# DMA transposes for the f16 operands and biases on TensorE in a two-block graph network kernel

## The diff under test

- The normalised h (three times) and o are split in their natural layout, the high half by ACT and the low half by DVE, and one DMA transpose (issued by SyncE, as those of the probabilities) turns both halves into the operand tile. The float32 transposes of h and o on TensorE go.
- The biases of block 0 come into PSUM by one more f16 matmul for each of the six products, on a group of 32 rows. POOL's addition of the self bias goes, and the left and right values become scaled copies by ACT instead of DVE operations with a bias.
- Low halves of the probabilities of groups 2 and 3 are made by DVE, those of 0 and 1 by POOL as before.
- x is loaded a second time for the residual, and the adjacency a second time for the scores.
- The pipeline has one more stage (t-5), and the order of all engines and the assignment of PSUM banks are new. Three pairs of graphs ahead of the loop become four, two behind it three.

The core of the diff:

```diff
+        h_split = [sb(f"h_split{s}", [128, 2, D], F16) for s in range(3)]
+        hT = [sb(f"hT{s}", [128, 2, C, 128], F16) for s in range(3)]
+        hT_hi, hT_lo = [hT[s][:, 0] for s in range(3)], [hT[s][:, 1] for s in range(3)]
...
+            def load_x_again(g):
+
+                i = 2 * g.pair + g.parity
+                if g.back(2).begun():
+                    sp.wait_ge(res_step[0], g.back(2).done())
+                sp.dma_start(x_res[:, g.parity, :], x[bass.ds(i, 1), :, :].rearrange("a n d -> n (a d)")
+                             ).then_inc(x_res_loaded[g.parity], 16)
+
+            def load_adj_again(g):
+
+                i = 2 * g.pair + g.parity
+                if g.back(2).begun():
+                    sp.wait_ge(adj_scaled, g.back(2).done())
+                sp.dma_start(adj_late[:, g.parity, :], adj[bass.ds(i, 1), :, :].rearrange("a n m -> n (a m)")
+                             ).then_inc(adj_late_loaded[g.parity], 16)
...
+            def turn_h(s, read_last, g):
+                ready = sp.to_reg(g.done()) if g.in_loop() else g.done()
+                if g.back(1).begun():
+                    read = sp.to_reg(g.back(1).done()) if g.in_loop() else g.back(1).done()
+                    sp.wait_ge(consts_made, 12)
+                    sp.wait_ge(read_last, read)
+                else:
+                    sp.wait_ge(consts_made, 12)
+                sp.wait_ge(hT_lo_made[s], ready)
+                sp.dma_start_transpose(hT[s][:, :, :, :].rearrange("p a c n -> p (a c) n"),
+                                       h_split[s][:, :, :].rearrange("p a d -> p (a d)")).then_inc(h_turned[s], 16)
...
+                if g1.exists():
+                    load_adj_again(g1)
+                if g3.exists():
+                    turn_h(2, v_done, g3)
+                if g5.exists():
+                    turn_o(g5)
+                if t.exists():
+                    turn_h(0, val_done[0][SELF], t)
+                if g4.exists():
+                    turn_probs(0, g4)
+                    turn_probs(2, g4)
+                if g1.exists():
+                    turn_h(1, val_done[1][SELF], g1)
+                if g4.exists():
+                    turn_probs(3, g4)
+                    turn_probs(1, g4)
+                if g5.exists():
+                    store(g5)
+                if g2.exists():
+                    load_x_again(g2)
...
-            def self_bias(l, g):
-                pool.wait_ge(self_copied[l], g.done())
-                if g.back(1).begun():
-                    pool.wait_ge(ctx_made[l], g.back(1).done())
-                pool.tensor_tensor(self_val[l][:, :], self_raw[l][:, :], bd[:, l, SELF, :],
-                                   ALU.add).then_inc(self_made[l], 1)
...
+            def h_hi_of(s, made, g):
+
+                act.wait_ge(made, g.done())
+                if g.back(1).begun():
+                    act.wait_ge(h_turned[s], g.back(1).turned())
+                act.activation(h_split[s][:, 0, :], h_nat[s][:, :], ACT.Relu).then_inc(hT_hi_made[s], 1)
...
+            def side_values(l, side, g):
+
+                w = (LEFT, RIGHT)[side]
+                act.wait_ge(val_done[l][w], g.done())
+                if g.back(1).begun():
+                    act.wait_ge(ctx_done[l], g.back(1).done())
+                act.activation(val[l][:, side, 0:D], val_ps[l][w][:, 0:D], ACT.Copy,
+                               scale=VAL_SCALE).then_inc(val_made[l][side], 1)
...
+            def h_lo_of(s, g):
 
                 dve.wait_ge(hT_hi_made[s], g.done())
-                dve.scalar_tensor_tensor(hT_lo[s][:, :, :], t_ps[s].rearrange("p (c n) -> p c n", c=C), 0.0,
-                                         hT_hi[s][:, :, :], ALU.max, ALU.subtract).then_inc(hT_lo_made[s], 1)
-
-
-
-
-
-
+                if g.back(1).begun():
+                    dve.wait_ge(h_turned[s], g.back(1).turned())
+                dve.scalar_tensor_tensor(h_split[s][:, 1, :], h_nat[s][:, :], 0.0, h_split[s][:, 0, :],
+                                         ALU.max, ALU.subtract).then_inc(hT_lo_made[s], 1)
...
+            def probs_lo(r, g):
+
+                dve.wait_ge(prob_hi_made[r], g.done())
+                if g.back(1).begun():
+                    dve.wait_ge(probs_turned[r], g.back(1).turned())
+                dve.tensor_tensor(prob_hl[:, r, 1], prob[:, r], prob_hl[:, r, 0],
+                                  ALU.subtract).then_inc(prob_lo_made[r], 1)
...
+                if g1.exists():
+                    digcn_scale(0, g1)
+                if g2.exists():
+                    total_squared(1, g2)
+                if g1.exists():
+                    shift(0, g1)
+                    h_lo_of(1, g1)
+                if g3.exists():
...
-            def transposes(s, made, g):
-
-                pe.wait_ge(made, g.done())
-                for c in range(C):
-                    ins = pe.transpose(t_ps[s][:, c * 128:(c + 1) * 128], h_nat[s][:, c * 128:(c + 1) * 128], ident[:, :])
-                ins.then_inc(tr_done[s], 1)
...
+            def value_biases(l, g):
+
+                if g.first():
+                    pe.wait_ge(bias_ready, 16 * 3)
+                for w in range(3):
+                    rows = slice(32 * w, 32 * (w + 1))
+                    pe.matmul(val_ps[l][w][:, 0:D], bias_one[rows, :], bias_hi[rows, l, :], start=True, stop=False)
```

More of the change, by code:

```diff
@@ L257, in two_gnn_blocks @@
         squares_made = [sem(f"squares_made{l}") for l in range(L)]
+        h_turned = [sem(f"h_turned{s}") for s in range(3)]
         hT_hi_made = [sem(f"hT_hi_made{s}") for s in range(3)]
@@ L290, in run_pipeline @@
         def run_pipeline(eng, step):
-            first, last = 3, B // 2
+            first, last = 4, B // 2
             for pair in range(first):
@@ L299, in run_pipeline @@
                     step(Graph(pair, parity, B - 1))
-            for pair in range(last, last + 2):
+            for pair in range(last, last + 3):
                 for parity in range(2):
@@ L309, in load_x @@
                 if g.back(2).begun():
-                    sp.wait_ge(res_step[0], g.back(2).done())
+                    sp.wait_ge(ln0_step[3], g.back(2).done())
                 sp.dma_start(x_in[:, g.parity, :], x[bass.ds(i, 1), :, :].rearrange("a n d -> n (a d)")
@@ L339, in turn_probs, with turn_o @@
                                        prob_hl[:, r].rearrange("p a c m -> p (a c m)")).then_inc(probs_turned[r], 16)
+            def turn_o(g):
+                ready = sp.to_reg(g.done()) if g.in_loop() else g.done()
+                if g.back(1).begun():
+                    read = sp.to_reg(g.back(1).done()) if g.in_loop() else g.back(1).done()
+                    sp.wait_ge(consts_made, 12)
+                    sp.wait_ge(wo_done, read)
+                else:
+                    sp.wait_ge(consts_made, 12)
+                sp.wait_ge(oT_lo_made, ready)
+                sp.dma_start_transpose(oT[:, :, :, :].rearrange("p a c n -> p (a c) n"),
+                                       o_split[:, :, :].rearrange("p a d -> p (a d)")).then_inc(o_turned, 16)
             load_x(Graph(0, 0, B - 1))
@@ L357, in step @@
             def step(t):
-                g1, g2, g3, g4 = t.back(1), t.back(2), t.back(3), t.back(4)
+                g1, g2, g3, g4, g5 = t.back(1), t.back(2), t.back(3), t.back(4), t.back(5)
                 if t.exists():
@@ L445, in step @@
                 if g3.exists():
+                    rstd_of(3, g3, res_step[3])
+                if t.exists():
+                    rstd_of(0, t, ln0_step[2])
+                if g4.exists():
+                    probs_lo(0, g4)
+                if g1.exists():
+                    rstd_of(1, g1, ctx_var_made[0])
+                if g2.exists():
+                    rstd_of(2, g2, ctx_var_made[1])
+                if g4.exists():
+                    probs_lo(1, g4)
+                if t.exists():
+                    diagonal_adj(t)
+                if g3.exists():
                     residual_and_bias(g3)
+                if g4.exists():
+                    v_lo_of(g4)
                 if g2.exists():
                     scale_adj(g2)
[L449 to L471, removed]
             pool.wait_ge(bias_bounds_made, len(spread))
@@ L544, in self_copy @@
                 if g.back(1).begun():
-                    act.wait_ge(self_made[l], g.back(1).done())
-                act.activation(self_raw[l][:, :], val_ps[l][SELF][:, 0:D], ACT.Copy,
+                    act.wait_ge(ctx_made[l], g.back(1).done())
+                act.activation(self_val[l][:, :], val_ps[l][SELF][:, 0:D], ACT.Copy,
                                scale=VAL_SCALE).then_inc(self_copied[l], 1)
+            def side_values(l, side, g):
[5 more added lines that the diff above has]
+                               scale=VAL_SCALE).then_inc(val_made[l][side], 1)
             def qk_hi(n, g):
@@ L562, in probs_hi, with o_hi_of @@
```

(201 more changed lines are left out.)

414 lines of the change are left out of this document (137 added, 277 removed).

## What the kernel has to compute

```python
def layer(h, params):                       # block 0, two layers (l = 0, 1)
    u = jnp.einsum('bid,bjd->bij', h, h) / temper
    delta = jax.nn.softmax(u, axis=-1) * adjacency_matrix
    attn = delta / (jnp.sum(delta, axis=-1, keepdims=True) + 1e-10)
    hl, hs, hr = h @ wl.T + b_l, h @ ws.T + b_s, h @ wr.T + b_r
    ctx = attn*upper @ hl + diag(attn)[..., None] * hs + attn*lower @ hr
    return jax.nn.relu((ctx - mean) / jnp.sqrt(var + LN_EPS) * g + beta)

# block 1: 12 heads of 32, the adjacency as a bias of the scores
q, k, v = x @ Wq.T, x @ Wk.T, x @ Wv.T + bv
a = softmax(q @ k.T * SCALE + encoding_bias)   # per head, with a mask for rows that are all zero
out = concat_heads(a @ v) @ Wo.T + bo
```

## Where the time went without the edit

| what | value |
|---|---|
| time, median of 3 (lowest to highest) | 3041.59 us (3039.66 to 3046.52) |
| profiled execution, its own time | 3024.52 us |
| its span | 3022.8 us |
| granted TensorE clock, mean | 0.992 |
| PE busy | 2824.5 us, 93% |
| DVE busy | 2753.5 us, 91% |
| ACT busy | 1965.4 us, 65% |
| POOL busy | 1394.7 us, 46% |
| DMA, share of 16 engines | 24.2% |

### One profiled run, no edit

How to read it: one execution, slowest core, us unless ns; L and a number is a source line. 1 busy time by engine, 2 the same in 40 slices (tenths; PEclk the granted TensorE clock), 3 DMA queues, 4 the chain that set the end, 5 groups by cost and what they waited for, 6 DMA issues and landing times. The chain is left out here.

```text
span 3022.8 us, 95931 instructions
## 1 busy us (share of the span) xinstructions
PE 2824.5 (93%) x30464; PEld 1967.8 (65%) x30464; DVE 2753.5 (91%) x10706; ACT 1965.4 (65%) x7307; POOL 1394.7 (46%) x1809
## 2 busy tenths in 40 slices
PE   0899999999999999999999999999999999999996
PEld 0566666666666666666666666666666666666664
DVE  7699999999999999999999999999999999999995
ACT  1366666666666666666666666666666666666665
POOL 0244444444444444444444444444454444444443
PEclk9999999999999999999999999999999999999997
DMA  3122222222222222222222222222222222222222
GB/s 117 19 55 53 57 56 52 57 56 52 60 53 52 60 53 54 58 53 55 59 53 53 60 52 53 60 50 55 60 53 54 58 53 54 58 53 55 57 53 53
DMA packets 471375, 168.12 MB, mean 56 GB/s; under 512 B 416816, under 2 KB 471344, under 8 KB 471344
## 3 DMA queue, kind: packets, MB, share of 16 engines
q1 hardware_dynamic: 470624, 167.73, 24.2%
q10 hardware_dynamic: 720, 0.01, 0.0%
HBM read 41.83 MB, written 25.17 MB: 22 GB/s over the span
## 5 line engine op out<-in xcount | busy, mean ns | idle before, releaser
L1070 PE MATMUL bank<-wd_hi,hT_hi 128*128 128x384 f16 x2304 | 753.4, 327 | 0.0
L1071 PE MATMUL bank<-wd_lo,hT_hi 128*128 128x384 f16 x2304 | 753.2, 327 | 0.0
L1072 PE MATMUL bank<-wd_hi,hT_lo 128*128 128x384 f16 x2304 | 753.0, 327 | 0.0
L538 ACT ACTIVATE score_junk<-score_neg 128x128 f32<-128x128 f32 x1536 | 452.7, 297 | 248.0 <-DVE top_neg L839 247.5
L528 ACT ACTIVATE prob<-score_neg,shifted_top 128x128 f32<-128x128 f32 x1536 | 499.5, 389 | 94.7 <-DVE shifted_top L780 94.7
L433 POOL TENSOR_TENSOR prob_hl<-prob,prob_hl 128x384 f16<-128x384 f32 x512 | 497.9, 973 | 118.4 <-ACT prob_hl L562 118.4
L398 POOL TENSOR_TENSOR rstd<-var,half_neg 128x1 f32<-128x1 f32 x512 | 312.8, 611 | 348.3 <-DVE var L796 267.3
L839 DVE CUSTOM_DVE_ANT_0 score_neg<-bank,adj_s,scl 128x128 f32<-128x128 f32 x1536 | 438.5, 346 | 1.2 <-issue 1.1
L1070 PE MATMUL bank<-hT_hi,wm_hi 128*128 128x128 f16 x2304 | 395.7, 220 | 2.5 <-DVE hT_lo L686 2.5
L1071 PE MATMUL bank<-hT_lo,wm_hi 128*128 128x128 f16 x2304 | 395.7, 220 | 0.0
L1072 PE MATMUL bank<-hT_hi,wm_lo 128*128 128x128 f16 x2304 | 395.6, 220 | 0.0
(11 more groups left out here) (155 smaller groups left out, 7650.7 us busy)
## 6 DMA issues: line engine op xcount, KB each, us to landing
x_in<-in_x SPq DMA_DIRECT2D x128, 192.0 KB, 2.4
out<-out_sb SPq DMA_DIRECT2D x128, 192.0 KB, 1.9
adj_in<-in_adj SPq DMA_DIRECT2D x128, 64.0 KB, 1.8
pT<-prob_hl SPq DMA_TRANSPOSE x512, 2.7
wd_raw<-in_w_digcn SPq DMA_DIRECT2D x6, 576.0 KB, 7.9
wm_raw<-in_w_mha SPq DMA_DIRECT2D x4, 576.0 KB, 11.0
bd<-in_b_digcn SPq DMA_DIRECT2D x6, 192.0 KB, 8.5
lnw<-in_ln_w SPq DMA_DIRECT2D x2, 192.0 KB, 8.1
```

The lines of the kernel that those rows point to most:

```text
L538: ins = act.activation(score_junk[:, r, c, :], score_neg[:, r, c, :], ACT.Copy, accum_out=score_sum[:, r, c:c + 1])
L1070: pe.matmul(out_ap, a_hi, b_hi, start=first, stop=False)
L1071: pe.matmul(out_ap, a_hi, b_lo, start=False, stop=False)
L1072: return pe.matmul(out_ap, a_lo, b_hi, start=False, stop=last)
```

## Measured

New time over old: 0.9256, so faster.

The changed kernel takes 2814.54 us (median of four, 2813.15 to 2816.58) against 3040.62 us before: ratio 0.9256, 95% interval 0.9239 to 0.9273, 226 us less, or 1.77 us for each of 128 graphs. The same operation of POOL comes round every 20.92 us in the trace of after (48 graphs from 991.85 to 1996.01 us) and every 22.60 us in that of before (44 graphs).

The account below looks back on a forecast made before the run. TensorE was taken to bound the kernel: 22.7 us a graph less 1.8 net plus 0.2 of stalls gives 21.1, so 3041.6 - 205 + 5 for filling, about 2840 us. Range 2770 to 2940 us.

Parts of the forecast that it names:

- 1.8 us a graph taken off TensorE: TensorE's net saving: 2.14 us a graph of transposes and their waits less 0.34 us of bias matmuls, leaving 20.9 us.
- 0.2 us of stalls: Added per graph for little slack and DVE's low half of layer 1 waiting for ACT behind shift, giving 21.1 us.
- 5 us for filling the pipeline: Whole run: the fifth stage adds about 10 us of filling, the shorter bias preparation gives back some 5.
- TensorE's list alone as the limit: TensorE, busy 97.37 of 100 us in mid-run, bounds the kernel; its list falls from 22.7 to 20.9 us a graph.
- The price of the transposes: Three float32 transposes of h and one of o leave TensorE, each 0.36 us from start to next matmul.
- The bias matmuls: Six added on TensorE, 384 columns on 32-row groups; three priced like one, about 0.17 us, six at 0.34 us.
- The waits: TensorE's three transposes of h wait 30.6 us in 44 graphs; 0.70 us a graph was expected back with their removal.
- DVE was forecast at 19.9 us a graph: DVE's 20.95 us less four side values of 0.544 us given to ACT, plus two low halves at 0.558 us.
- ACT gained 1.1 us a graph, not 2: ACT's load, 66.73 of 100 us busy before, was to gain about 2 us without ACT becoming the limit.
- The way to the other side: Eight DMA transposes a graph in one in-order queue delay matmuls 1.9 us a graph, about 3080 us; slower given 0.10.

## Afterwards

### Why the prediction was right in direction and range, and which steps were off

The prediction gave 2840 us, 2770 to 2940: 1.8 us a graph taken off TensorE, less 0.2 us of stalls, and 5 us for filling the pipeline. 2814.54 us was measured; between the two profiled executions a graph fell from 22.60 to 20.92 us, 1.68 us where 1.6 were forecast. That the total came so near is in part luck, because steps that were off offset each other.

- **The main cause is two things, not one.** TensorE sets the pace after the change (100.00 us busy of 100), and two kinds of time were taken off it. The first is waiting. In the kernel before, POOL's full-width operations delayed DVE's operations with two operands in SBUF, and TensorE waited for h_nat from DVE. With those POOL operations cut to one element in the kernel before, and its transposes kept, the time fell from 3045 to 2902 us, 143 us; in its trace the step from the value matmul ahead of them to the transposes of h_nat, 0.55 and 1.19 us in turn from graph to graph before, is 0.16 us. That is 143 of the 226 us in size. The changed kernel has diag_junk at 279 ns instead of 643, with 32% of POOL's time busy instead of 46%, and TensorE without a wait between 250 and 2650 us; that its share of the gain is these same 143 us is not shown. The second is TensorE's own list: twelve transposes cost 162 us when put back as dead weight, and the bias matmuls cost 91 us, as the kernel without them showed, so the net of these two runs is 162 - 91 = 71 us, where 226 - 143 = 83 us are left to explain. The gap of 12 us is no larger than what the kernel before moved from one group of runs to the next (3030 to 3045 us).
- **The two add up only with the rest of the change.** The prediction took TensorE's list alone as the limit, so that time taken off it comes back. With POOL's work cut, leaving out the transposes in the old order gave only 59 us (2902 to 2844), as TensorE then waited on DVE, which was busy 93.95 of 100 us. The changed kernel without its bias matmuls gives TensorE the same number of matmuls and took 2723 us, 120 us less than that. What else the change brings, the new order, the fifth stage and a shorter list for DVE, is in these 120 us; no run parts them.
- **The price of the transposes was near.** Forecast 4 x 0.36 = 1.44 us a graph; put back, they cost 1.27.
- **The bias matmuls were sized at half.** The step took three matmuls on different 32-row groups to cost as much as one of 384 columns, 0.34 us for the six, by four 128-column score matmuls that start within 0.06 us. Left out, the six gave 0.71 us a graph. The timeline shows 0.27 us from the start of three to the next matmul and 0.10 us more ahead of them.
- **The waits were sized too small and put down to the wrong thing.** I counted the 0.70 us that the transposes waited for h_nat as going with the transposes. But 1.12 us a graph (0.93 in the traces) came back with the transposes kept in place, when POOL was made light. And without the transposes but with POOL as it was, the kernel of before took 3099 us, slower than with them: hT_lo, reading SBUF instead of PSUM, took 1101 instead of 553 ns.
- **DVE was forecast at 19.9 us a graph and needs 0.8894 x 20.92 = 18.6.** I moved operations at their old means. Two of these means held POOL's delays: diag_junk 643 to 279 ns, twice a graph, and inv_kept 592 to 166 ns are 2 x 0.364 + 0.426 = 1.15 us a graph. The 0.2 us of stalls that I added on TensorE's side did not come, though DVE does wait 0.7 us a graph for ACT between the shift and the low half of layer 1: the time of DVE had slack.
- **ACT gained 1.1 us a graph, not 2** (0.6673 x 22.60 = 15.1 to 0.7718 x 20.92 = 16.1 us), and did not become the limit. The 5 us for filling came out: span less 128 graphs is 130 us before and 135 after.
- **The way to the other side did not come.** The fear was that matmuls wait for the eight DMA transposes a graph, which stand in one in-order queue. TensorE waited for turned h only near the two ends of the run, 73.1 us in the first 250 us and 7.6 us behind 2650; the kernel before waited up to 67.8 us for its first h_nat too.
- **The new division between POOL and DVE is part of the gain.** With all four low halves back on POOL the changed kernel took 2858.81 us, 44 us more: the shift that makes h_nat took 1165 instead of 552 ns, and TensorE waited for k_lo.

On the delays between DVE and POOL the Trainium skill, "SBUF — State Buffer", section "Who interferes with whom", says that "A DVE instruction with two SBUF inputs contends with a GpSimd instruction that reads SBUF". This case's traces agree: hT_lo with one operand in PSUM took 553 ns beside a busy POOL, with both in SBUF 1101 ns, and 580 ns when POOL's operations were cut.

What stays open: how much of the freed DVE time in the changed kernel is owed to POOL's smaller load and how much to the new order, which keeps the operations apart. The run with two operations back on POOL says that their number or their place matters, but doesn't part them. Within the 120 us above, the new order, the fifth stage and the moved DVE work were not measured one by one. Nor were the second loads of x and the adjacency tried alone.

### What to carry to other kernels

Before an operation is moved at its mean duration, its shortest and longest instances are worth a look: a mean of 643 ns that was 0.28 us alone and 1.01 us under a POOL operation is a price of the neighbour, not of the operation. Taking work off the engine that sets the pace can lose (3099 against 3030 us here) where it turns a PSUM operand of DVE into a second SBUF operand while POOL is busy. Waits of TensorE are read from start to start: the busy share of 97.37% in the kernel before leaves 0.6 us a graph idle, while 0.9 us (in the traces) to 1.1 us (in the times) came back when POOL's work was cut.

### What the runs showed of the hardware that was not expected

- DVE and POOL can both be delayed when they overlap: with the transposes left out of the kernel before, hT_lo and POOL's self bias, 0.55 and 0.99 us in their shortest instances, took 1.35 and 1.31 us side by side.
- Three bias matmuls of 384 columns on 32-row groups took 0.27 us from their start to the next matmul, and the matmul ahead of them was followed 0.10 us late, so 0.37 us, where one full matmul of 384 columns takes 0.16 us.
- Eight DMA transposes a graph of 128 x 768 f16 in one queue, each 2.7 to 2.8 us from issue to landing, with the DMA share at 0.52, left TensorE without a wait in the trace between 250 and 2650 us.
